# First normalisation, its transposition and the narrow convolution by halves on VectorE, and the stored halves moved later, in an eight-graph GNN stack

## The chip, the core and the metric

The program runs on one core of a Trainium2 chip. A core has TensorE (PE, matrix products and transposes; its weight loads are listed as PEld), VectorE (DVE), ScalarE (ACT), GpSimd (POOL) and queues of DMA. Each engine takes its own instructions in the order in which they are written and waits on semaphores that others raise. The metric is the device time of the whole program, in microseconds (us); lower is better.

## What is computed

Eight graphs (`x` is 8 x 1024 x 128, `adj` 8 x 1024 x 1024) go through four layers, each `x = layernorm(x + layer(x))`:

```
L0: relu(x @ W[:d] + (adj @ x) @ W[d:] + b)
L1: conv1 (1 tap) -> bn -> relu -> conv2 (17 taps) -> bn -> relu(h + x);
    A = exp(-dist(s, s)), s = x @ w_se + b;  x_nmp = A @ relu(x @ w_msg + b);  GRU of both with x
L2: attention with 4 heads: leaky(s_left_i + s_right_j + adj_ij * we), masked, softmax over j, @ h
L3: three hops with adj / rowsum(adj):  sum_k conv_w[k] * adj_norm^k (h W)
```

The change is at the border from L0 to L1: the layernorm of L0, the transposed copy of its result, and conv1. It also moves the traffic by which L3 gets the adjacency matrix back.

## The kernel before

**Tiles.** A graph is 8 tiles (T) of 128 rows. A float32 operand of a product is split into a float16 high part and a float16 rest (`_hi`, `_lo`), and a product is three matmuls (`three`). The adjacency matrix of a graph is transposed on PE and kept in `t_hi`, `t_lo`. L3 of the same graph comes two graphs later, so the two halves are written to DRAM (`keep`, eight DMAs of 512 KB, to `kept_hi`, `kept_lo`) and read back (`reload`, eight more, to `hop_hi`, `hop_lo`) before the first hop.

**What runs at once.** While graph a is in L0 and L1 (`layers`), graph a-1 is in the attention L2, and graph a-2 in L3 (`hops`). `in_order` writes one list of steps and each engine walks through the same list, doing the steps that are its own. `plan` gives each step of `layers` a weight w; the attention of graph a-1 is cut into 64 quarters (half a head each: the scores on DVE, `leaky` and `probs` on ACT, 4 transposes on PE, a copy by ACT, an eighth of a tile's products) and they are dealt out behind the steps in proportion to the weights. SHIFT says by how many steps ACT and DVE come later than PE with their share of a step. The two SHIFT figures of x1T and conv1 are (1, 1). SP issues nearly all DMAs, in the same list, so its queue is blocked while it waits for one of them: the load of the next score tile (`load_e`) waits for DVE's scores, and the copy of `h2` for the last product of the attention.

**Around the change.** For graph a: PE forms the four pieces of the aggregation (`aggregate`, steps agg0 to agg3, two tiles each); DVE adds each piece to `x0` one step later (L1270 to L1276). `norm0` then does all 8 tiles: 8 BN_STATS and 8 BN_AGGR on DVE (`layer_norm`, L1230, L1234), four small operations on POOL (`inv_std(0)`: the variance plus epsilon L637, the power L640, and, for this normalisation alone, minus the mean L646 and its product with the inverse deviation L649), and ACT scales and shifts the 8 tiles (`norm0_b`, L1008). PE transposes the 8 tiles (`x1T`, L724); ACT makes a float32 copy `xT` and then `xT_hi` of 1024 columns each, DVE makes `xT_lo` (L1220); PE does conv1 (six matmuls of 512 columns); ACT makes relu (`fa`, L1034) and `c_hi`, DVE `c_lo`, and with these conv2 begins, 102 matmuls of 512 columns. `s_rows` is two matmuls in float32 (`xT,w_seT`) between conv1 and conv2, and the second needs ACT's copy of the first.

In graph 0 no attention runs beside this, in graph 1 no hops, and after graph 7 `alone` does the steps of the last two graphs.

## Time and profile before

| | us |
|---|---|
| three timed runs, median (lowest to highest) | 2110.39 (2106.07 to 2111.37) |
| the profiled execution, device time | 2109.17 |
| its span in the trace | 2107.4 |
| PE, DVE, ACT, POOL busy | 1607.8, 1328.4, 1266.9, 165.6 |

The profiled execution is 1.2 us below the median. No engine is busy for more than 76% of the span, so the time is made by the places where the engines wait for one another. Each graph from the third on takes some 236 to 239 us: its first statistics start at 483.94, 723.51, 962.39, 1201.38, 1436.16 and 1671.84 us.

### The profile page before, as it was taken

What the parts mean: (1) busy time and instruction counts of PE and PEld (TensorE: products, weight loads), DVE (VectorE), ACT (ScalarE), POOL (GpSimd) and SP (SyncE); (2) the same over time, 40 slices, a digit from 0 to 9 for tenths busy, and PEclk for the clock granted to TensorE, in tenths of its full rate; (3) what the DMA queues carried; (4) which work ended last, traced back from release to release, by engine and by line L of the source; (5) the groups of instructions that cost most, each with busy time, mean ns of one, the idle gap of its engine ahead of it and who ended that gap; (6) DMA issues with size and microseconds to landing.
All of it is one profiled execution on the core that took longest, in us unless ns stands there. A gap on an engine that the chain in (4) does not pass through costs nothing. (4 is left out here: it accounts for less than half of the span.)

```text
span 2107.4 us, 41094 instructions
## 1 busy us (share of the span) xinstructions
PE 1607.8 (76%) x16483; PEld 1150.6 (55%) x16483; DVE 1328.4 (63%) x2993; ACT 1266.9 (60%) x1918; POOL 165.6 (8%) x176
## 2 busy tenths in 40 slices
PE   3685577767987798877987688877988788867854
PEld 2423543464656655555656656555656656645744
DVE  2364457666767576766767576776767576775632
ACT  2232456775577656765677556775577656777730
POOL 0000000001002000011002000011002000030021
PEclk9797788888999799988999799988999799977978
DMA  3201320152003510163003520163003510032020
GB/s 110 101 0 59 122 101 11 60 201 111 22 11 131 181 71 11 51 221 111 12 21 104 207 71 12 51 221 111 15 17 108 204 71 11 21 118 94 22 91 11
DMA packets 57829, 172.69 MB, mean 82 GB/s; under 512 B 7786, under 2 KB 17544, under 8 KB 57512
## 3 DMA queue, kind: packets, MB, share of 16 engines
q1 hardware_dynamic: 55336, 161.68, 21.5%
q0 software_dynamic: 2304, 8.39, 1.1%
q8 instruction: 132, 2.16, 0.4%
q14 instruction: 57, 0.47, 0.1%
HBM read 123.77 MB, written 37.88 MB: 77 GB/s over the span
## 5 line engine op out<-in xcount | busy, mean ns | idle before, releaser
L905 PE MATMUL psum<-ident,work 128*128 128x128 f32 x2048 | 339.0, 306 | 86.5 <-ACT work L991 49.3
L905 PEld LDWEIGHTS psum<-ident,work 128*128 128x128 f32 x2048 | 263.6, 157 | 156.4 <-ACT work L991 67.2
L1133 ACT ACTIVATE work<-work,ebias 128x1024 f32<-128x1024 f32 x256 | 294.1, 1149 | 71.9 <-DVE ebias L1449 71.9
L1127 ACT ACTIVATE work<-work,sl 128x1024 f32<-128x1024 f32 x256 | 292.5, 1150 | 42.8 <-DVE zmax L1432 42.6
L1432 DVE CUSTOM_DVE_ANT_0 work<-escore,sr 128x1024 f32<-128x1024 f32 x256 | 309.7, 1215 | 1.8 <-PE psum L905 1.1
L685 PE MATMUL psum<-vk_hl,hop_hi 128*128 128x128 f16 x3072 | 276.2, 222 | 22.9 <-DVE vk L1516 12.6
L991 ACT ACTIVATE work<-psum 128x1024 f32<-128x1024 f32 (+1 forms) x256 | 225.4, 881 | 109.5 <-PE psum L685 83.7
L685 PE MATMUL psum<-vk_hl,hop_lo 128*128 128x128 f16 x1536 | 269.5, 222 | 0.0
L685 PEld LDWEIGHTS psum<-vk_hl,hop_hi 128*128 128x128 f16 x3072 | 244.1, 100 | 38.0 <-DVE vk L1516 16.0
L637 POOL TENSOR_SCALAR rstd<-mv 128x8 f32<-128x8 f32 x32 | 18.0, 563 | 1861.7 <-DVE mv L1234 1861.7
L1220 DVE TENSOR_TENSOR side<-side 128x512 f16<-128x512 f32 (+1 forms) x144 | 107.7, 748 | 86.0 <-ACT side L991 85.5
L991 ACT ACTIVATE side<-side 128x512 f16<-128x512 f32 x128 | 80.4, 628 | 124.6 <-PE psum L685 91.9
L685 PEld LDWEIGHTS psum<-vk_hl,hop_lo 128*128 128x128 f16 x1536 | 153.2, 100 | 0.0
L749 PE MATMUL psum<-ident,side 128*128 128x128 f32 x512 | 86.8, 312 | 81.4 <-DVE xT_lo L1220 34.1
L685 PE MATMUL psum<-work,h 128*32 128x128 f32 x4096 | 139.5, 294 | 1.1 <-ACT work L991 1.1
L685 PEld LDWEIGHTS psum<-work,h 128*32 128x32 f32 x4096 | 119.6, 119 | 17.0 <-issue 13.5
L685 PE MATMUL psum<-c_hi,w_hi 128*128 128x512 f16 x320 | 125.6, 392 | 2.5 <-issue 2.5
L685 PE MATMUL psum<-c_lo,w_hi 128*128 128x512 f16 x320 | 125.3, 392 | 0.0
L685 PE MATMUL psum<-c_hi,w_lo 128*128 128x512 f16 x320 | 125.1, 391 | 0.0
L1516 DVE SCALAR_TENSOR_TENSOR vk<-psum,rinv,vk 128x128 f32<-128x128 f32 x192 | 58.3, 345 | 105.0 <-PE psum L685 105.0
L991 ACT ACTIVATE t_hi<-psum 128x512 f16<-128x512 f32 x128 | 72.0, 614 | 82.7 <-PE psum L749 82.4
L749 PEld LDWEIGHTS psum<-ident,side 128*128 128x128 f32 x512 | 65.8, 160 | 97.6 <-issue 60.2
(185 smaller groups left out, 3162.2 us busy)
## 6 DMA issues: line engine op xcount, KB each, us to landing
side<-in_adj SPq DMA_DIRECT2D x64, 512.0 KB, 4.9
escore<-in_adj SPq DMA_DIRECT2D x64, 512.0 KB, 4.2
kept_hi<-t_hi SPq DMA_DIRECT2D x32, 512.0 KB, 6.2
kept_lo<-t_lo SPq DMA_DIRECT2D x32, 512.0 KB, 6.2
sr<-kept_rows SPq DMA_DIRECT2D x32, 512.0 KB, 6.4
hop_hi<-kept_hi SPq DMA_DIRECT2D x32, 512.0 KB, 7.5
hop_lo<-kept_lo SPq DMA_DIRECT2D x32, 512.0 KB, 8.7
side<-in_x SPq DMA_DIRECT2D x8, 512.0 KB, 4.0
```

The source lines that it names most:

```text
L637: pool.tensor_scalar(rstd, mv[:, :, 1], LN_EPS, None, ALU.add)\
L685: return pe.matmul(o, lhsT, rhs, start=start, stop=stop)
L749: last = pe.transpose(q[:, col(m)], side[:, ADJ_SLOT[t % 3], col(4 * i + m)], ident[:, :])
L905: last = pe.transpose(q[:, col(j)], zbuf[:, i % H, col(4 * end + j)], ident[:, :])
L991: act.activation(dst, src, ACT.Copy, scale=scale).then_inc(S[name], 1)
L1127: act.activation(zbuf[:, h, :], zbuf[:, h, :], ACT.Prelu, bias=sl2[:, b % 2, t, h:h + 1], scale=1.0, alpha=SLOPE2) .then_inc(S["leaky_made ...
L1133: act.activation(zbuf[:, h, :], zbuf[:, h, :], ACT.Exp, bias=ebias[:, t % 2, h:h + 1], scale=1.0, accum_out=rsum[:, t, h:h + 1]) .then_inc ...
L1220: dve.tensor_tensor(dst, x, y, sub).then_inc(S[name], 1)
L1432: dve.tensor_tensor_reduce(out=zbuf[:, h, :], in0=e, in1=sr[:, h, :], scale=1.0, scalar=-3e38, op0=add, op1=mx, accum_out=zmax[:, t % 2, h ...
L1516: ins = dve.scalar_tensor_tensor(vk[:, t, :], q[:, i * P:(i + 1) * P], rinv3[:, b % 3, t:t + 1], vk[:, t, :], mul, add)
```

## The change

- The normalisation is done in two halves of 4 tiles. The statistics of each piece of the aggregation are taken one piece later (`stats0`), so that only the last ones are left at the end; POOL computes the inverse deviation per half and no shift; DVE applies mean and deviation (`norm0_b`) in place of ACT.
- x1T is two halves in two banks, with two steps; ACT copies `xT_hi` of a half, DVE makes `xT_lo` of it, and the float32 copies `xT` come last, each after the `xT_lo` of its half. conv1 is two halves with a relu, a `c_hi` and a `c_lo` each, all in one step.
- `norm0` of the first half is placed in step agg3, of the second in step sum. The weights of the steps sum to conv1 go from 6.1 to 4.8 together, and so the quarters of the attention between them.
- `reload` moves from the steps adj2 to adj8 to the steps agg0 to x1T, `keep` from conv2_0 to conv2_7 to unit1 to unit8.

```diff
-            + [f"ln{k}_{n}" for k in range(4) for n in ("stats", "mv", "eps", "pow", "neg", "rstd", "done")]}
+            + [f"ln{k}_{n}" for k in range(4) for n in ("stats", "mv", "eps", "rstd", "done")]}
...
-                "x1T": [("rs_made", 0, 4)], "conv1": [("x1T_lo", 0, 1)],
-                "conv2": [("conv1_made", 0, 1)],
+                "x1T_0": [("rs_made", 0, 3)], "x1T_1": [("rs_made", 0, 4)],
+                "conv1_0": [("x1T_f", 0, 1)], "conv1_1": [("x1T_f", 0, 2)],
+                "conv2": [("conv1_made", 0, 2)],
...
+                steps += [(tag, "reload", j) for j, tag in enumerate(
+                    ("agg0", "agg1", "agg2", "agg3", "sum", "norm0", "norm0_b", "x1T"))]
...
-                    then(f"agg{g}", ("aggregate", a, g), w=1)
-                then("sum", w=0.5)
-                then("norm0", ("norm0", a), w=2)
-                then("norm0_b", ("norm0_b", a))
-                then("x1T", ("x1T", a))
-                then("x1T_b", w=0.6)
-                then("conv1", ("conv1", a))
+                    then(f"agg{g}", ("aggregate", a, g), *([("norm0", a, 0)] if g == 3 else []), w=1)
+                then("sum", ("norm0", a, 1), w=0.8)
+                then("norm0", ("norm0_b", a, 0), w=0.8)
+                then("norm0_b", ("norm0_b", a, 1), ("x1T", a, 0), w=0.8)
+                then("x1T", ("x1T", a, 1), w=0.8)
+                then("x1T_b", w=0.8)
+                then("conv1", ("conv1", a, 0), ("conv1", a, 1), w=0.8)
...
-                    if j < 8:
-                        extra = extra + [("keep", a, j)]
...
+                for j in range(8):
+                    units[j + 1].append(("keep", a, j))
...
-                        if 0 <= b - 1 and 3 <= len(weights) <= 10:
-                            parts[-1].append(("reload", b - 1, len(weights) - 3))
...
+            def norm0(a, i):
+                tiles = slice(4 * i, 4 * i + 4)
+                rstd = rstds[:, 0, tiles]
+                wait_apart(pool, (S["ln0_mv"], count("ln0_mv", a, i + 1)))
+                pool.tensor_scalar(rstd, mvs[:, 0, tiles, 1], LN_EPS, None, ALU.add)\
+                    .then_inc(S["ln0_eps"], 1)
+                made(pool, "ln0_eps", a, i + 1)
+                pool.tensor_tensor(rstd, rstd, minus_half[:, 0:4], ALU.pow).then_inc(S["ln0_rstd"], 1)
...
-            def norm0_b(a):
-
-                rstd = rstds[:, 0, :]
-                made(act, "ln0_rstd", a, 1)
-                for t in range(T):
-                    x = x0[:, t, :]
-                    ins = act.activation(x, x, ACT.Identity, bias=shift[:, t:t + 1],
-                                         scale=rstd[:, t:t + 1])
-                ins.then_inc(S["ln0_done"], 1)
...
+            def x1T(a, i):
+                q = wait_full(act, a, f"x1T_{i}")
+                copy(xT_hi[:, i * HALF:(i + 1) * HALF], q, "x1T_hi")
+                if i == 1:
+                    for j in range(2):
+                        made(act, "x1T_lo", a, j + 1)
+                        copy(xT[:, j * HALF:(j + 1) * HALF], slot[f"QA{j}"], "x1T_f")
...
+                if c:
+                    stats0(a, c - 1)
...
+            def norm0(a, i):
+                if i == 1:
+                    stats0(a, 3)
+                    made(dve, "rs_made", a, 4)
+                    dve.reciprocal(rinv3[:, a % 3, :], rinv3[:, a % 3, :]).then_inc(S["rinv_made"], 1)
+                wait_apart(dve, (S["ln0_stats"], count("ln0_stats", a, 2 * i + 2)))
+                for t in range(4 * i, 4 * i + 4):
+                    ins = dve.bn_aggr(mvs[:, 0, t, :], stats[:, t, :])
+                ins.then_inc(S["ln0_mv"], 1)
+
+            def norm0_b(a, i):
+                made(dve, "ln0_rstd", a, i + 1)
+                for t in range(4 * i, 4 * i + 4):
+                    x = x0[:, t, :]
+                    ins = dve.tensor_scalar(x, x, mvs[:, 0, t, 0:1], rstds[:, 0, t:t + 1], sub, mul)
+                ins.then_inc(S["ln0_done"], 1)
```

How the rows stand on the engines is shown for graph 4, from the last piece of the aggregation on. In the names, `work` holds scores and probabilities of the attention (a row `work<-work,sl` is a leaky, `work,rsum<-work,ebias` a probs, `work<-psum` the copy of a transposed head), `side` holds `x0`, and `ISA work,zmax<-escore,sr` is the scores of one head. ACT, before:

```order
L1133 ACTIVATE work,rsum<-work,ebias 128x1024
L1008 ACTIVATE side<-side,shift,rstd 128x128 x8
L991 ACTIVATE work<-psum 128x1024
L1127 ACTIVATE work<-work,sl 128x1024 x2
L1133 ACTIVATE work,rsum<-work,ebias 128x1024
L991 ACTIVATE work<-psum 128x1024
L1133 ACTIVATE work,rsum<-work,ebias 128x1024
L991 ACTIVATE xT<-psum 128x1024
L991 ACTIVATE xT_hi<-psum 128x1024
L1119 ACTIVATE work<-psum 128x512
```

ACT, with the change:

```order
L1138 ACTIVATE work,rsum<-work,ebias 128x1024
L998 ACTIVATE work<-psum 128x1024
L1132 ACTIVATE work<-work,sl 128x1024
L998 ACTIVATE xT_hi<-psum 128x512
L1132 ACTIVATE work<-work,sl 128x1024
L1138 ACTIVATE work,rsum<-work,ebias 128x1024
L998 ACTIVATE xT_hi<-psum 128x512
L998 ACTIVATE xT<-psum 128x512 x2
L998 ACTIVATE work<-psum 128x1024
L1138 ACTIVATE work,rsum<-work,ebias 128x1024
L1036 ACTIVATE fa<-psum,bn_shift,bn_scale 128x512 x2
```

The eight scaling operations are gone from ACT, and the first copy of the transposed features stands after one leaky, where before a copy, two leakys, two probs and another copy stood ahead of it; the float32 copies come behind `xT_hi`. DVE, before:

```order
L1280 RECIPROCAL rinv<-rinv 128x8
L1230 BN_STATS stats<-side 128x6 x8
L1234 BN_AGGR mv<-stats 128x2 x8
L1462 RECIPROCAL rsum<-rsum 128x4
L1467 TENSOR_TENSOR attn<-psum,rsum 128x128
L1470 TENSOR_TENSOR attn<-attn,x 128x128
L1472 SCALAR_TENSOR_TENSOR attn<-attn 128x128
L1474 TENSOR_TENSOR x<-x,attn 128x128
L1432 ISA work,zmax<-escore,sr 128x1024
L1432 ISA zmax 128x1
```

DVE, with the change:

```order
L1295 RECIPROCAL rinv<-rinv 128x8
L1298 BN_AGGR mv<-stats 128x2 x4
L1491 RECIPROCAL rsum<-rsum 128x4
L1496 TENSOR_TENSOR attn<-psum,rsum 128x128
L1499 TENSOR_TENSOR attn<-attn,x 128x128
L1501 SCALAR_TENSOR_TENSOR attn<-attn 128x128
L1503 TENSOR_TENSOR x<-x,attn 128x128
L1305 TENSOR_SCALAR side<-side,mv,rstd 128x128 x4
L1461 ISA work,zmax<-escore,sr 128x1024
L1461 ISA zmax 128x1
L1305 TENSOR_SCALAR side<-side,mv,rstd 128x128 x4
L1461 ISA work,zmax<-escore,sr 128x1024
```

The two halves of the normalisation stand around one head's scores. The last four BN_STATS are in the row just above this piece. PE, before, from the end of the aggregation:

```order
L905 MATMUL psum<-ident,work 128x128 x8
L933 MATMUL psum<-ident,attT 128x128
L905 MATMUL psum<-ident,work 128x128 x16
L724 MATMUL psum<-ident,side 128x128 x8
L905 MATMUL psum<-ident,work 128x128 x8
L685 MATMUL psum<-work,h 32x128 x32
L685 MATMUL psum<-xT_hi,w_hi 128x512
```

PE, with the change:

```order
L912 MATMUL psum<-ident,work 128x128 x8
L940 MATMUL psum<-ident,attT 128x128
L912 MATMUL psum<-ident,work 128x128 x8
L782 MATMUL psum<-ident,side 128x128 x4
L912 MATMUL psum<-ident,work 128x128 x4
L782 MATMUL psum<-ident,side 128x128 x4
L912 MATMUL psum<-ident,work 128x128 x4
L690 MATMUL psum<-xT_hi,w_hi 128x512
```

The first half is transposed after 16 of the attention's transposes, not after 24; of the work between the aggregation and conv2, four transposes (one quarter) come behind the start of conv2 in the new order, and eight transposes and the products `work,h` go from ahead of conv1 to behind it.

## Rows read from the trace of the kernel before

**Rows 1.** Page, part 1: busy us, share of the span, instructions

```profile
PE 1607.8 (76%) x16483; PEld 1150.6 (55%) x16483; DVE 1328.4 (63%) x2993; ACT 1266.9 (60%) x1918; POOL 165.6 (8%) x176
```

**Rows 2.** Stretches: us, PE, PEld, DVE, ACT, POOL busy, PEclk, DMA share, GB/s

```profile
77.90:99.30 21.40, 7.60 (x19) 2.82 (x20) 4.91 (x20) 7.95 (x13) 2.39 (x4) 0.60 0.00 0
267.50:296.00 28.50, 15.00 (x118) 9.34 (x115) 13.84 (x38) 21.35 (x33) 3.45 (x4) 0.76 0.43 166
...
962.10:989.30 27.20, 13.59 (x117) 8.96 (x117) 15.24 (x56) 20.62 (x32) 7.54 (x6) 0.79 0.24 84
...
1671.50:1699.00 27.50, 14.84 (x119) 9.58 (x119) 15.33 (x57) 20.93 (x33) 7.82 (x6) 0.75 0.25 89
```

**Rows 3.** DVE's timeline, graph 4: start us, us, instructions, [idle before <- releaser]

```profile
961.67 0.43 DVE L1276 SCALAR_TENSOR_TENSOR side<-c_lo,side 128x256 f32<-128x256 f32 x1
...
962.39 1.59 DVE L1230 BATCH_NORM_STATS2 stats<-side 128x6 f32<-128x128 f32 x8
964.13 0.85 DVE L1234 BATCH_NORM_AGGREGATE mv<-stats 128x2 f32<-128x6 f32 x8
...
966.32 1.22 DVE L1432 CUSTOM_DVE_ANT_0 work<-escore,sr 128x1024 f32<-128x1024 f32 x1
...
980.30 1.23 DVE L1220 TENSOR_TENSOR xT_lo<-psum,xT_hi 128x1024 f16<-128x1024 f32 x1 [11.21 <-ACT xT_hi L991]
...
987.97 1.22 DVE L1220 TENSOR_TENSOR c_lo<-fa,c_hi 128x1024 f16<-128x1024 f32 x1
...
992.48 2.13 DVE L1245 TENSOR_SCALAR x<-x,mv,rstd 128x128 f32<-128x128 f32 x8
```

**Rows 4.** POOL's timeline, graph 4

```profile
965.19 0.24 POOL L637 TENSOR_SCALAR rstd<-mv 128x8 f32<-128x8 f32 x1 [39.30 <-DVE mv L1234]
965.51 1.77 POOL L640 TENSOR_TENSOR rstd<-rstd,minus_half 128x8 f32<-128x8 f32 x1
967.48 1.31 POOL L646 TENSOR_SCALAR mv<-mv 128x8 f32<-128x8 f32 x1 [0.20 <-POOL rstd L640]
...
985.20 1.57 POOL L637 TENSOR_SCALAR rstd<-mv 128x8 f32<-128x8 f32 x1 [16.13 <-DVE mv L1234]
986.86 2.73 POOL L640 TENSOR_TENSOR rstd<-rstd,minus_half 128x8 f32<-128x8 f32 x1
```

**Rows 5.** ACT's timeline, graph 4

```profile
969.11 3.18 ACT L1008 ACTIVATE side<-side,shift,rstd 128x128 f32<-128x128 f32 x8 [3.37 <-POOL shift L649]
...
978.35 1.01 ACT L991 ACTIVATE xT<-psum 128x1024 f32<-128x1024 f32 x1
...
980.72 0.59 ACT L991 ACTIVATE work<-psum 128x512 f32<-128x512 f32 x1
```

**Rows 6.** PE's timeline, graph 4

```profile
973.25 1.12 PE L905 MATMUL psum<-ident,work 128*128 128x128 f32 x4 [6.81 <-ACT work L991]
...
978.14 1.95 PE L685 MATMUL psum<-work,h 128*32 128x128 f32 x64
...
982.96 0.60 PE L905 MATMUL psum<-ident,work 128*128 128x128 f32 x4
...
986.91 1.04 PE L685 MATMUL psum<-xT,w_seT 128*64 128x512 f32 x2 [2.35 <-ACT side L1051]
...
989.29 0.59 PE L685 MATMUL psum<-c_hi,w_hi 128*128 128x512 f16 x1 [0.17 <-issue]
...
994.66 0.66 PE L940 MATMUL psum<-ident,x 128*128 128x128 f32 x4 [0.57 <-DVE x L1245]
```

**Rows 7.** Stretches as in rows 2: read-back, gap, conv2

```profile
930.00:940.00 10.00, 7.02 (x83) 5.44 (x73) 6.60 (x15) 8.31 (x14) 0.00 (x0) 1.00 0.87 294
...
972.00:977.00 5.00, 3.36 (x15) 2.96 (x16) 0.00 (x0) 5.00 (x7) 0.00 (x0) 0.50 0.00 0
...
1010.00:1020.00 10.00, 10.00 (x115) 6.13 (x114) 8.74 (x11) 7.60 (x12) 0.00 (x0) 1.00 0.01 2
```

**Rows 8.** SP's queue, graph 4

```profile
960.70 1.28 SPq L564 DMA_DIRECT2D kept_hi<-t_hi  x1
986.15 0.33 SPq L599 DMA_DIRECT2D escore<-in_adj  x1
```

**Rows 9.** Page, part 6: median us from issue to landing

```profile
hop_lo<-kept_lo SPq DMA_DIRECT2D x32, 512.0 KB, 8.7
```

More of the change, by code:

```diff
@@ L77, in gnn_stack_kernel @@
         "l0": [f"l0_{c}" for c in range(4)],
-        "conv": ["x1T", "conv1", "conv2"],
+        "conv": ["x1T_0", "x1T_1", "conv1_0", "conv1_1", "conv2"],
         "side": ["s_0", "s_1", "nsqr_0", "nsqr_1", "msg_0", "msg_1"],
@@ L93, in gnn_stack_kernel @@
             "nmp": "QA0", "turn1": "QA", "sl": "R1", "rows": "R1", "att": "R0", "hops": "R2"}
+    BANK |= {f"{use}_{i}": f"QA{i}" for use in ("x1T", "conv1") for i in range(2)}
     BANK |= {f"adj{j}": THREE[j % 3] for j in range(2 * T)}
@@ L157, in gnn_stack_kernel @@
         rstds = sb("rstd", [P, 4, T])
-        shift = sb("shift", [P, T])
         fa = sb("fa", [P, N])
@@ L315, in gnn_stack_kernel @@
         SHIFT = {"project": (1, 1), "x0T": (1, 1), "aggregate_in": (1, 1), "adjacency": (0, 1),
-                 "aggregate": (0, 1), "norm0_b": (0, 0), "x1T": (1, 1), "conv1": (1, 1), "s_rows": (1, 1),
+                 "aggregate": (0, 1), "norm0_b": (0, 0), "norm0": (0, 0), "x1T": (1, 1), "conv1": (1, 1), "s_rows": (1, 1),
                  "s_sum": (0, 1), "s_parts": (0, 0), "s_sides": (0, 0), "conv2": (0, 1), "conv2_b": (0, 1),
@@ L407, in alone @@
                 then("start", w=17)
-                for tag in hops(c):
+                for tag in ("agg0", "agg1", "agg2", "agg3", "sum", "norm0", "norm0_b", "x1T"):
+                    then(tag, w=0)
+                for tag in list(hops(c))[:-8]:
                     then(tag, w=1.3)
@@ L770, in aggregate, with conv1 @@
                 fill_done(last, f"l0_{c}")
-            def x1T(a):
-                both(a, "ln0_done")
-                transposed(a, "x1T", x0)
-            def conv1(a):
-                both(a, "x1T_hi", "x1T_lo")
-                q = may_fill(pe, a, "conv1")
-                for i in range(2):
-                    last = three(q[:, half(i)], w_hi[:, W_CONV1, :], w_lo[:, W_CONV1, :],
-                                 xT_hi[:, half(i)], xT_lo[:, half(i)])
-                fill_done(last, "conv1")
+            def x1T(a, i):
+                made(pe, "ln0_done", a, i + 1)
+                q = may_fill(pe, a, f"x1T_{i}")
+                for j in range(4):
+                    last = pe.transpose(q[:, col(j)], x0[:, 4 * i + j, :], ident[:, :])
+                fill_done(last, f"x1T_{i}")
+            def conv1(a, i):
+                made(pe, "x1T_hi", a, i + 1)
+                made(pe, "x1T_lo", a, i + 1)
+                q = may_fill(pe, a, f"conv1_{i}")
+                fill_done(three(q, w_hi[:, W_CONV1, :], w_lo[:, W_CONV1, :],
+                                xT_hi[:, half(i)], xT_lo[:, half(i)]), f"conv1_{i}")
             def conv2(a, c):
@@ L1025, in aggregate_in, with x1T, conv1 @@
                 copy(y_hi[:, :, 0:D], by_tile(q[:, :]), "y_hi_made", scale=1 / WS)
-            def x1T(a):
-                halves_of(a, "x1T", xT_hi, xT)
-            def conv1(a):
-                q = wait_full(act, a, "conv1")
-                if a:
+            def x1T(a, i):
+                q = wait_full(act, a, f"x1T_{i}")
[4 more added lines that the diff above has]
+                        copy(xT[:, j * HALF:(j + 1) * HALF], slot[f"QA{j}"], "x1T_f")
+            def conv1(a, i):
+                q = wait_full(act, a, f"conv1_{i}")
+                if a and i == 0:
                     act.wait_ge(S["h2_copied"], 16 * a)
-                act.activation(fa[:, :], q[:, :], ACT.Relu, bias=bn_shift[:, 0:1],
+                act.activation(fa[:, i * HALF:(i + 1) * HALF], q, ACT.Relu, bias=bn_shift[:, 0:1],
                                scale=bn_scale[:, 0:1]).then_inc(S["conv1_made"], 1)
-                made(act, "conv1_made", a, 1)
-                copy(c_hi[:, inner], fa[:, :], "c_hi_made")
+                if i == 1:
+                    for j in range(2):
+                        made(act, "conv1_made", a, j + 1)
+                        copy(c_hi[:, PAD + j * HALF:PAD + (j + 1) * HALF],
+                             fa[:, j * HALF:(j + 1) * HALF], "c_hi_made")
             def conv2_b(a):
```

51 lines of the change are left out of this document (25 added, 26 removed).

## Prediction

> **What bounds the kernel now.** I read the page first: the busiest engine, PE, works 76% of the span [rows 1], so time is lost where engines wait. Next I took the list of waits by engine and releaser, and looked for one that recurs once a graph: DVE waits 11.21 us for ACT's `xT_hi` [rows 3]. Then I cut out, for each graph, the stretch from the last addition into `x0` to the first matmul of conv2, and read it engine by engine for graph 4. It takes 21.4 us in graph 0, some 22 us of its 28.5 in graph 1 (that stretch is cut with some margin), and 27.2 to 28.4 us in graphs 2 to 7, of which graph 4 and graph 7 are shown; PE works 13.6 of the 27.2 [rows 2]. The reader should see one chain there. The last sum ends at 962.1. DVE takes 8 statistics and 8 aggregates until 965.0 [rows 3]. POOL's four operations end at 969.1 [rows 4]. ACT, which has waited 3.4 us, scales 8 tiles until 972.3 [rows 5], and behind it stands the copy for which PE has been idle 6.8 us [rows 6]. ACT is then full: from 972 to 977 it works 5.00 of 5.00 us [rows 7], with attention ahead of the transposed features, which it copies only at 978.35 [rows 5], though PE had them by 976.1. `xT_lo` comes at 980.3, `c_lo` at 987.97 [rows 3], conv2 at 989.29 [rows 6]. The granted clock of PE is 0.50 from 972 to 977, its lower level (1.2 GHz), after the stretch without work [rows 7]. Once conv2 runs, PE is busy 10.00 of 10.00 us at clock 1.00 [rows 7]: there PE is the bound.
>
> **The gap in a graph with attention.** I walk through the new order with durations of graph 4 (halves of merged rows).
> DVE: two of the four remaining statistics are of the third piece, two of the fourth: 4 x 0.20 = 0.8 (half of 1.59), then 4 aggregates at 0.4 (half of 0.85) [rows 3], done at 963.6 with the semaphore between, for 965.0 before.
> POOL: 0.24 + 1.77 [rows 4] gives the inverse deviations at 965.9; 1.31 + 0.20 for the shift are gone. The first half's were made during the aggregation.
> DVE has its attention tail meanwhile (1.5 us up to 965.1; before, the same tail ended at 966.3, ahead of the scores [rows 3]), then normalises 4 tiles in 1.1 (half of the 2.13 that eight such operations take on `x` [rows 3]) until 966.2, scores of a head 1.22 [rows 3] until 967.5, and the second half until 968.6; the next scores end at 969.8.
> PE transposes the first half from 966.2, the second from 968.6, each 1.1 us at the low clock (the rate of the 1.12 in [rows 6]).
> ACT has neither the 3.18 us of scaling nor the wait. Its leaky needs the scores of 967.5, so the first `xT_hi`, 0.6 like other copies of 512 columns [rows 5], runs at 968.7. Then leaky (to 970.9) and probs (972.1), the second `xT_hi` until 972.6. DVE makes `xT_lo` until 973.4 while ACT makes the first `xT`; the second `xT` ends at 974.0. The new wait of ACT is for `xT_lo`; behind it stand a copy, a probs and the relu, and it costs 0.2.
> PE starts conv1 at 973.3, and at the low clock its six matmuls last until 975.9. Eight transposes and a tile's products (1.95 [rows 6]) that stood ahead of conv1 before now follow it, until 979.4. ACT has the relus and `c_hi` at 978.7, DVE `c_lo` at 979.5 (two halves of about 0.7 for 1.22 [rows 3]).
> So PE is late next, not `c_lo`: the first `s_rows` lasts until 980.5, ACT copies it by 981.1, the second (1.04 [rows 6]) until 982.2, four transposes 0.6 [rows 6]. **conv2 starts at 982.8 for 989.3: 6.5 us earlier.**
>
> **What is given back.** One quarter of attention, four transposes, leaves the gap and lands in the PE-bound stretch: 0.60 [rows 6] + 1.95/8 = 0.8 us. The wait of 0.57 before the transposes of `x` [rows 6] may go, and the first five matmuls of conv2, 0.4 apart where later ones are 0.2 apart, may find the clock already up: up to 1.1 us more. I leave that in the range. Net: 6.5 - 0.8 = **5.7 us a graph**.
>
> **What else changes.** ACT's halved operations pay 2 x 0.59 for 1.00 [rows 5] four times: +0.7 against -3.18; both lie in the walk. DVE gains 2.15 us of work a graph in a stretch where it worked 15.2 of 27.2 us [rows 2], so idle time hides it; were that cover gone, it would cost its 2.15.
>
> **Stores and read-backs.** Each is 8 x 512 KB per graph, about 14 us at the 294 GB/s of the read-back's stretch [rows 7]. The read-backs leave the adjacency stage, where DMA is 0.87 busy [rows 7], but I found PE's waits for adjacency tiles there to be small in the list of waits, so nothing is gained. They take the stores' places in the gap (the DMA share there is 0.24 over the stretch [rows 2]); in SP's new order all eight stand ahead of the score load that blocks SP until 986.15 [rows 8], so they are issued by some 963 and land by some 977; the first hop comes in the last part of conv2, over 30 us later. The stores go later, into a stretch in which DMA is 0.01 busy [rows 7]. Bounds: 0.5 us a graph either way, an estimate: half a tenth on each of ACT's some ten activations of 1024 columns while DMA runs; I take 0, since the same DMA leaves another place.
>
> **Graphs 0 and 1.** In graph 0 the chain is bare: POOL 2.39 and ACT's scaling [rows 2, 5] are all on it. The walk gives: second statistics 79.6, POOL 81.8, second half normalised 83.0, transposed 84.2, `xT_hi` 84.8, `xT_lo` 85.5, conv1 done 88.1 at the low clock (the stretch's mean is 0.60 [rows 2]), `s_rows` with ACT's copy between 91.8, conv2 at 92.0 for 99.3: 7.3 us. Graph 1 has attention and no hops, and gives up the same quarter; its chain is shorter, I take 5.
>
> **Sum.** 6 x 5.7 + 7.3 + 5 = 46.5 us from 2109.2 of the profiled execution, 2062.7; its own time is 1.2 below the median of the runs shown, so 2063.9 by the median. Forecast **2064**.
>
> **Rival A: POOL is held by DVE.** A one-operand operation of POOL takes 0.24 in one place, 1.31 and 1.57 in others, and the power 1.77 or 2.73, where DVE runs scores or one-operand passes at that time [rows 4]. Now DVE waits for POOL with attention queued behind it on DVE. Price: (1.57 - 0.24) + (2.73 - 1.77) = 2.3 us a graph, 8 x 2.3 = 18: 2082. Against: for the second half, POOL starts while DVE does its two-operand tail, as at 965.19, when it took 0.24 [rows 4]. The Trainium skill (SBUF — State Buffer, "SBUF: two separate sides") says the port pair that VectorE shares with GpSimd is an exclusive lock, held for a whole instruction. By that rule a held POOL pays 2.3 us; the long rows agree, and the 0.24 beside the tail is a case that escapes it.
>
> **Rival B: the attention fills the gap anyway.** ACT works 20.6 of the 27.2 us [rows 2]. If its work, not the chain, sets the length, only its own relief counts: 3.18 - 0.7 = 2.5 us a graph, 20 in all: 2090. Against: ACT waits 3.4 us there [rows 5] and DVE 11.2 [rows 3].
>
> **Rival C, slower: the first hop waits for the read-back.** The last read-backs stand close behind the copy of `h2` and a score load, on which SP can be blocked (25 us between the two rows of [rows 8]). It decides if the last pair gets behind the next blocked load, issued in the last part of conv2: then PE waits for the rest, 8 us (about the 8.7 us of a piece from issue to landing [rows 9]), in seven graphs: 56 - 46 = 10 slower, 2120. Against: the order has them ahead of that load.
>
> **Rival D: the halves gain more.** If `c_lo` at 979.5 sets the start and the clock stays up, 9.8 + 1.1 - 0.8 = 10 us a graph: 2030.
>
> **How the numbers follow.** Forecast, 2045 to 2078: 0.58. A: 0.13. B: 0.11. C: 0.05. D: 0.06. No change, because another wait behind conv2 takes the gain (each stage runs on its own chain): 0.07. The likeliest is 2064. To leave no more than 2 in 10 out I take in A, B nearly, and the nearer part of D: 2036 to 2091. About 0.3%, 6 us, is what a measurement can tell from no change. Faster: 0.58 + 0.13 + 0.11 + 0.06 = 0.88, less 0.02 for parts of B that come to nothing: 0.86; same 0.08; slower 0.06.
>
> **What would show it.** In the new profile: the stretch from last sum to conv2 at some 21 us in graphs 2 to 7 and 14 in graph 0; DVE's wait of 11.2 gone or under 4; POOL's pair for the second half at 2.0, not 4.3; conv2 released by PE's own queue, not by `c_lo`; no PE wait for `hop_hi`. It is wrong if the stretch shrinks and the period from graph to graph (236 to 239 us) doesn't, or if DVE's wait for `rstd` shows in the list.

## The result, and the profile after

| | us | ratio to before, 95% interval |
|---|---|---|
| before, median of 4 runs beside it | 2110.88 (2106.07 to 2116.88) | |
| changed, median of 4 runs | 2028.14 (2024.71 to 2029.06) | 0.9611 [0.9593, 0.9629] |
| forecast | 2064, range 2036 to 2091 | |

The change is faster, as forecast, but by 82.7 us and not by 46.5; the time lies below the range. The profiled execution took 2028.6 us, its span is 2026.8, so 80.6 us less than the span of before. PE works 21 us less and DVE 20 more than in [rows 1].

Page of the changed kernel, part 1:

```profile
PE 1586.4 (78%) x16483; PEld 1144.9 (56%) x16483; DVE 1348.1 (67%) x3073; ACT 1243.4 (61%) x1886; POOL 163.9 (8%) x176
```

The same stretches as [rows 2], from the start of the last addition into `x0` to the first matmul of conv2, in graphs 0, 1, 4 and 7 (us, then PE, PEld, DVE, ACT, POOL busy, PEclk, DMA share, GB/s):

```profile
77.86:91.14 13.28, 6.80 (x19) 2.33 (x19) 6.39 (x23) 5.44 (x9) 1.41 (x2) 0.74 0.00 0
261.19:281.42 20.23, 12.83 (x111) 7.25 (x110) 13.38 (x40) 15.94 (x24) 3.00 (x3) 0.83 0.09 28
924.21:944.15 19.94, 13.88 (x115) 8.77 (x114) 16.42 (x56) 16.04 (x26) 4.13 (x4) 0.74 0.44 161
1600.03:1620.16 20.13, 13.73 (x116) 8.60 (x114) 16.26 (x56) 16.04 (x26) 4.12 (x4) 0.75 0.43 154
```

Measured alike, the four stretches of before are 21.73, 26.25, 27.62 and 27.42 us, and 27.4 to 27.7 in all of graphs 2 to 7 (the prediction cut them with some margin: 27.2 to 28.4). The rows inside graph 4, first DVE's, which answer to [rows 3] (start us, us, instructions, [idle before <- releaser]):

```profile
924.55 0.87 DVE L1288 BATCH_NORM_STATS2 stats<-side 128x6 f32<-128x128 f32 x4
...
925.57 0.38 DVE L1298 BATCH_NORM_AGGREGATE mv<-stats 128x2 f32<-128x6 f32 x4
...
927.29 1.11 DVE L1305 TENSOR_SCALAR side<-side,mv,rstd 128x128 f32<-128x128 f32 x4
928.32 1.22 DVE L1461 CUSTOM_DVE_ANT_0 work<-escore,sr 128x1024 f32<-128x1024 f32 x1
...
929.46 1.11 DVE L1305 TENSOR_SCALAR side<-side,mv,rstd 128x128 f32<-128x128 f32 x4
...
934.54 0.69 DVE L1225 TENSOR_TENSOR xT_lo<-psum,xT_hi 128x512 f16<-128x512 f32 x1 [1.96 <-ACT xT_hi L998]
...
939.79 1.29 DVE L1225 TENSOR_TENSOR c_lo<-fa,c_hi 128x512 f16<-128x512 f32 x2 [1.10 <-ACT c_hi L998]
```

POOL's, which answer to [rows 4]; the first pair belongs to the first half and is off the path:

```profile
919.82 1.66 POOL L653 TENSOR_SCALAR rstd<-mv 128x4 f32<-128x4 f32 x1 [29.21 <-DVE mv L1298]
921.57 2.10 POOL L656 TENSOR_TENSOR rstd<-rstd,minus_half 128x4 f32<-128x4 f32 x1
926.15 0.23 POOL L653 TENSOR_SCALAR rstd<-mv 128x4 f32<-128x4 f32 x1 [2.48 <-DVE mv L1298]
926.46 1.22 POOL L656 TENSOR_TENSOR rstd<-rstd,minus_half 128x4 f32<-128x4 f32 x1
```

PE's, which answer to [rows 6], up to the start of conv2:

```profile
928.46 1.11 PE L782 MATMUL psum<-ident,side 128*128 128x128 f32 x4 [1.72 <-DVE side L1305]
...
930.63 1.12 PE L782 MATMUL psum<-ident,side 128*128 128x128 f32 x4 [0.21 <-DVE side L1305]
...
935.14 0.59 PE L690 MATMUL psum<-xT_hi,w_hi 128*128 128x512 f16 x1 [2.54 <-ACT xT L998]
...
940.75 1.07 PE L690 MATMUL psum<-xT,w_seT 128*64 128x512 f32 x2
942.69 1.04 PE L690 MATMUL psum<-xT,w_seT 128*64 128x512 f32 x2 [0.86 <-ACT side L1056]
943.66 0.66 PE L912 MATMUL psum<-ident,work 128*128 128x128 f32 x4
944.15 0.38 PE L690 MATMUL psum<-c_hi,w_hi 128*128 128x512 f16 x1
```

The 11.2 us for which DVE waited are now 1.96, POOL's four operations for the path are two, and the last thing ahead of conv2 is PE's own queue: `c_lo` is ready at 941.1, PE comes to conv2 at 944.15. But conv2 itself is shorter too, since its matmuls start at once 0.2 us apart, where in before the first five were 0.4 apart (PEclk 0.78 over the first 5 us). The first 5 us of conv2, before and changed:

```profile
989.29:994.29 5.00, 4.80 (x14) 1.51 (x14) 3.11 (x10) 3.85 (x6) 0.29 (x1) 0.78 1.02 413
```

```profile
944.15:949.15 5.00, 4.82 (x26) 2.35 (x24) 3.82 (x13) 2.44 (x5) 0.00 (x0) 1.00 0.13 52
```

**Where the time came from.** I cut both traces at ten marks in each graph and took the differences; this is worked out from the timelines, and the sum with the start and the tail is the 80.6 us of the spans.

| stretch | us gained, graphs 0 to 7 | of that, graph 4 |
|---|---|---|
| last sum to conv2 (the gap) | 60.1 | 7.7 |
| conv2 | 10.4 | 0.9 |
| last unit of the GNN (its last gate on DVE, L1409) to the norm applied behind it (L1250) | 9.8 | 1.8 |
| last adjacency tile to last sum (the aggregation) | 7.3 | 2.2 |
| all the rest, with start and tail | -7.0 | |

The cuts are at rows, and a row can hold two operations, so a sum of a stretch is good to some 0.6 us. The line of graph 4 runs from its last sum to the last sum of graph 5, so its aggregation is that of graph 5.

The period from graph to graph, 235 to 240 us before, is 225.1 to 225.3 in all of graphs 2 to 6.

### The profile page after: what moved, and what is told of

The parts are those of the page before. It is cut to its first block and busy times, and to the rows that moved or that the text cites. A ratio compares the mean times of both kernels' runs of the same rounds, so it can differ in the third digit from the quotient of the medians.

```text
span 2026.8 us, 41190 instructions
## 1 busy us (share of the span) xinstructions
PE 1586.4 (78%) x16483; PEld 1144.9 (56%) x16483; DVE 1348.1 (67%) x3073; ACT 1243.4 (61%) x1886; POOL 163.9 (8%) x176
## 5 line engine op out<-in xcount | busy, mean ns | idle before, releaser
L912 PE MATMUL psum<-ident,work 128*128 128x128 f32 x2048 | 333.8, 303 | 50.3 <-ACT work L1138 28.6
L690 PE MATMUL psum<-vk_hl,hop_hi 128*128 128x128 f16 x3072 | 282.8, 225 | 19.6 <-DVE vk L1545 9.3
L998 ACT ACTIVATE work<-psum 128x1024 f32<-128x1024 f32 (+1 forms) x256 | 225.3, 880 | 115.1 <-PE psum L690 97.0
L690 PE MATMUL psum<-vk_hl,hop_lo 128*128 128x128 f16 x1536 | 276.0, 225 | 0.0
L690 PEld LDWEIGHTS psum<-vk_hl,hop_hi 128*128 128x128 f16 x3072 | 248.7, 101 | 36.7 <-DVE vk L1545 13.1
L1225 DVE TENSOR_TENSOR side<-side 128x512 f16<-128x512 f32 (+1 forms) x144 | 107.8, 749 | 81.2 <-ACT side L998 80.6
L690 PE MATMUL psum<-work,h 128*32 128x128 f32 x4096 | 134.8, 287 | 1.1 <-ACT work L998 1.1
L642 POOL TENSOR_SCALAR rstd<-mv 128x8 f32<-128x8 f32 x24 | 12.0, 501 | 1430.2 <-DVE mv L1239 1430.2
L690 PEld LDWEIGHTS psum<-work,h 128*32 128x32 f32 x4096 | 115.5, 116 | 15.1 <-issue 12.2
L690 PE MATMUL psum<-c_hi,w_hi 128*128 128x512 f16 x320 | 121.5, 380 | 0.0
```

The costliest lines, as they stand in the source:

```text
L642: pool.tensor_scalar(rstd, mv[:, :, 1], LN_EPS, None, ALU.add)\
L690: return pe.matmul(o, lhsT, rhs, start=start, stop=stop)
L912: last = pe.transpose(q[:, col(j)], zbuf[:, i % H, col(4 * end + j)], ident[:, :])
L998: act.activation(dst, src, ACT.Copy, scale=scale).then_inc(S[name], 1)
L1225: dve.tensor_tensor(dst, x, y, sub).then_inc(S[name], 1)
```

## The experiments

The weights of a step set how many quarters of attention are dealt out behind it. In the tables "gap" is the stretch from last sum to conv2 in graph 4, "all gaps" what the eight gaps gain over before by the traces. Each ratio is to before run in the same round; the medians of before in these rounds lie between 2106.97 and 2113.96 us, so small differences are taken from ratios.

### Only the stores and read-backs moved, and everything but them

```diff
+                steps += [(tag, "reload", j) for j, tag in enumerate(
+                    ("agg0", "agg1", "agg2", "agg3", "sum", "norm0", "norm0_b", "x1T"))]
-                    if j < 8:
-                        extra = extra + [("keep", a, j)]
+                for j in range(8):
+                    units[j + 1].append(("keep", a, j))
```

> The kernel before with the stores and the read-backs moved as in the change, and nothing else: the same order of every other step. Theory: the DMA traffic is hidden in either place, so the 20 us that the change gained outside the gap (the stretch from the last sum of x0 to conv2) are not its doing: 2110 us, within 5. Rival: the read-backs held up the adjacency stage and the aggregation, and the stores held up the gap; then this alone gives most of the 20 us, 2090 us, with the stretch from the last t_lo to the last sum falling from 20.0 to 17.8 us in graphs 3 and 4.

> The changed kernel with the stores and the read-backs where they were before; the halves, the normalisation on VectorE and the new weights stay. Theory: within 5 us of the changed kernel, 2028 us. Rival (the traffic counts): 2048 us, and the stages outside the gap go back to their old lengths.

Before with this alone: 2108.85 us, ratio 1.0007 [0.9997, 1.0016]. The changed kernel without it: 2029.88, ratio 0.9632 [0.9617, 0.9647], against 0.9611 [0.9593, 0.9629] with it. Moving 8 MB of traffic per graph is worth nothing that these runs resolve, from either side. The SP queue of the changed kernel shows the placing that the prediction read out of the order: the last read-back of the group goes ahead of the score load that blocks SP.

```profile
925.22 0.39 SPq L577 DMA_DIRECT2D hop_lo<-kept_lo  x1
942.26 31.96 SPq L604 DMA_DIRECT2D escore<-in_adj  x2
974.32 1.39 SPq L569 DMA_DIRECT2D kept_hi<-t_hi  x1
```

### The weights, the engine and the halves apart

Four kernels: before with the new weights; the changed kernel with the old weights; before with the normalisation whole but on DVE and without POOL's shift, with new and with old weights.

```diff
-                then("sum", w=0.5)
-                then("norm0", ("norm0", a), w=2)
-                then("norm0_b", ("norm0_b", a))
-                then("x1T", ("x1T", a))
-                then("x1T_b", w=0.6)
-                then("conv1", ("conv1", a))
+                then("sum", w=0.8)
+                then("norm0", ("norm0", a), w=0.8)
+                then("norm0_b", ("norm0_b", a), w=0.8)
+                then("x1T", ("x1T", a), w=0.8)
+                then("x1T_b", w=0.8)
+                then("conv1", ("conv1", a), w=0.8)
```

```diff
+            def norm0_b(a):
+                made(dve, "ln0_rstd", a, 1)
+                for t in range(T):
+                    x = x0[:, t, :]
+                    ins = dve.tensor_scalar(x, x, mvs[:, 0, t, 0:1], rstds[:, 0, t:t + 1], sub, mul)
+                ins.then_inc(S["ln0_done"], 1)
```

> The kernel before with nothing changed but the weights of the six steps from sum to conv1 (6.1 in sum before, 4.8 now), so that one quarter of the attention goes from the adjacency's step y to adj2, one comes ahead of the aggregation instead of behind its first piece, and one leaves the gap. Theory: the gain outside the gap is mostly this dealing: the stretch from the last t_lo to the last sum falls from 20.0 to 17.9 us in graphs 3 and 4, since four transposes fill PE's wait at its start, and the whole gains 10 to 25 us, 2085 to 2100. Rival: the dealing costs the 0.8 us a graph that the prediction gave it and nothing else changes: 2110 to 2116 us.

> The changed kernel with the old weights on the six steps from sum to conv1 (0.5, 2, 1, 1, 0.6, 1), so that the attention's quarters are dealt as before the change. Theory: the gap keeps most of its gain, the stages outside it lose the 20 us: 2045 to 2055 us. Rival: the halves and VectorE make the whole gain, wherever the quarters stand: 2028 us, within 5.

> The kernel before with the new weights and with the normalisation applied by VectorE, all eight tiles at once; POOL makes no shift; the statistics, x1T and conv1 stay whole. Against the weights alone (2093 us, gap 29.2 us in graph 4). Theory: the normalisation on VectorE and the halves share the gain: 3 us off the gap (0.5 of POOL, 1.0 of the scaling, 1.5 as ACT's copy need not stand behind it), 26 us, 2068 us. Rival: VectorE alone makes nearly all of it, by freeing ACT: gap 20 to 22 us, 2030 to 2045 us. Other rival: without the halves VectorE's wait for POOL holds the scores behind it, and nothing is gained: 2090 us.

> The kernel before with the normalisation applied by VectorE, all eight tiles at once, and nothing else: old weights, no halves. Theory: the gap goes from 27.6 to about 25 us, 2088 us. Rival (halves and weights are needed for any gain, since ACT is full between 969 and 981 us in the kernel before): 2105 to 2110 us.

| kernel | weights | us | ratio | gap | all gaps |
|---|---|---|---|---|---|
| before | new | 2093.13 | 0.9932 [0.9917, 0.9946] | 29.2 | -9.3 |
| whole, on DVE | old | 2083.00 | 0.9888 [0.9861, 0.9915] | 24.1 | 24.2 |
| whole, on DVE | new | 2077.17 | 0.9855 [0.9841, 0.9870] | 25.0 | 13.4 |
| halves, on DVE (changed) | old | 2068.65 | 0.9819 [0.9801, 0.9837] | 23.3 | 34.7 |
| halves, on DVE (changed) | new | 2028.14 | 0.9611 [0.9593, 0.9629] | 19.9 | 60.1 |

The parts don't add up. "Halves" stands for all that the change does beside the weights and the move to DVE: the statistics one piece earlier, x1T and conv1 in halves, and the float32 copies last; these were not run apart. The halves bring 14 us with the old weights and 49 with the new; the new weights bring 15 us to before, 6 to the whole normalisation on DVE and 41 to the halves. The gaps hold most of this: with the old weights the halves gain them 10.5 us over the whole on DVE, with the new weights 46.7. Two expectations missed: with the old weights the changed kernel was to keep most of the gain of its gaps and take 2045 to 2055 us, but the gaps lose 25 us; and the whole on DVE with new weights took 2077 and not 2068.

Why the new weights lengthen the gap of before: a quarter's tail now stands on DVE ahead of the statistics, and scores follow them, so that POOL works beside DVE's scores. POOL and ACT of before with new weights, graph 4, where the last sum starts at 951.62:

```profile
956.11 1.01 POOL L637 TENSOR_SCALAR rstd<-mv 128x8 f32<-128x8 f32 x1 [37.75 <-DVE mv L1234]
957.20 2.49 POOL L640 TENSOR_TENSOR rstd<-rstd,minus_half 128x8 f32<-128x8 f32 x1
...
960.47 3.18 ACT L1008 ACTIVATE side<-side,shift,rstd 128x128 f32<-128x128 f32 x8 [5.91 <-POOL shift L649]
```

The pair takes 3.6 us where it took 2.1 in [rows 4], and ACT waits 5.9 us for 3.4. This is the mechanism of rival A, seen in another kernel than the one it was meant for.

Why the old weights cost the halves 3.3 us of gap: the rows of the changed kernel with old weights, ACT and PE, where the last sum starts at 940.21.

```profile
947.35 0.60 PE L782 MATMUL psum<-ident,side 128*128 128x128 f32 x4
...
950.20 0.57 ACT L998 ACTIVATE xT_hi<-psum 128x512 f16<-128x512 f32 x1
...
952.71 0.59 ACT L998 ACTIVATE xT_hi<-psum 128x512 f16<-128x512 f32 x1
...
952.78 3.64 PE L690 MATMUL psum<-work,h 128*32 128x128 f32 x64
956.36 0.61 PE L690 MATMUL psum<-xT_hi,w_hi 128*128 128x512 f16 x1
```

The second half is transposed by 948.0, but ACT comes to it at 952.71, behind the first copy, another copy and a probs; and PE has a tile's products ahead of conv1, 3.64 us at the low clock, and starts it 16.2 us after the sum, against 10.9 in the changed kernel, where that work comes behind conv1. So halving a chain pays most where each engine's list has the half next in line.

### A still lighter gap, and the first s_rows earlier

```diff
-                then("sum", ("norm0", a, 1), w=0.8)
+                then("sum", ("norm0", a, 1), w=0.5)
...
-                then("conv1", ("conv1", a, 0), ("conv1", a, 1), w=0.8)
+                then("conv1", ("conv1", a, 0), ("conv1", a, 1), w=0.5)
```

> The changed kernel with weights of 0.5 in place of 0.8 on the six steps from sum to conv1, so that one or two more quarters leave the gap. Theory: a quarter in the gap costs more than one beside conv2 or the units, as the old and new weights differ by 40 us of 2069: 2 to 3 us a graph less, 2005 to 2015 us. Rival: the gap has no more cover to lose; PE then idles and conv2 only gets longer: 2028 to 2040 us.

2060.48 us, ratio 0.9769 [0.9751, 0.9787]: 32 us slower than the changed kernel, where the theory had it 13 to 23 faster. In graph 4 the gap is 1.3 us shorter (18.7), but the stretch behind conv2 takes 10.7 us for 7.9 and that from the last unit to the statistics of the norm 16.3 for 13.2. Fewer quarters in the gap put more into stretches in which PE is the bound.

```diff
-                then("conv1", ("conv1", a, 0), ("conv1", a, 1), w=0.8)
-                then("s0", ("s_rows", a, 0), w=0.5)
+                then("conv1", ("conv1", a, 0), ("conv1", a, 1), ("s_rows", a, 0), w=0.8)
+                then("s0", w=0.5)
```

> The changed kernel with the first of the two s_rows matmuls directly behind conv1, ahead of the eight transposes and the products, so that ACT's copy of it and the second one no longer stand between attention and conv2. Theory: in the changed kernel the last thing before conv2 is this pair (940.75 to 944.15 us), not c_lo (done 941.0), so the gap shrinks by 1 to 2 us in every graph, 2015 to 2020 us. Rival: conv2 is PE-bound and its own stage only takes over the work that was ahead of it: 2028 us, within 3.

2026.38 us, ratio 0.9610 [0.9594, 0.9626]: no difference that can be told, and not the theory's 2015 to 2020. In graph 4 the gap is 0.6 us shorter and conv2 0.4 longer; in graphs 6 and 7 the aggregation took 19.6 us in place of 17.8.

### One quarter ahead of the aggregation

The new weights also move one quarter of graphs 2 to 7 from step agg0, behind the first aggregation, to adj8, ahead of it. First the changed kernel with that quarter back, then before with that quarter alone.

```diff
+                    if 1 <= b < B - 1:
+                        for tag, more in (("adj8", -1), ("agg0", 1)):
+                            quarters[len(quarters) - len(tags) + tags.index(tag)] += more
```

> The changed kernel; in graphs 2 to 7 one quarter of attention goes from step adj8 back to step agg0, where it stood before the change; everything else stays. Theory (the dealing matters through the clock of the aggregation): with 8 instead of 12 transposes between the last adjacency tile and the first aggregation, PE waits some 1.8 us there, its first 7 us of aggregation run at a granted clock near 0.63, and the stretch from the last t_lo to the last sum takes 19.8 to 20.1 us instead of 17.8: 6 x 2.1 = 13 us, 2041. Rival (only the gap behind the last sum counts): under 3 us, 2028 to 2031.

> The kernel before; in graphs 2 to 7 one quarter of attention goes from step agg0 to step adj8, nothing else. Theory: the aggregation stretch of graphs 2 to 4 falls from 20.0 to 17.8 us, that of graphs 5 to 7 (18.3) hardly: 3 x 2.1 + 3 x 0.4 = 7.5 us less, some 2101. Rival: the quarter is worth nothing where it stands, 2108.

With it back: 2042.49 us, ratio 0.9672 [0.9648, 0.9697], 14 us lost. Alone in before: 2098.96, ratio 0.9938 [0.9913, 0.9962], 13 us gained by ratio. The first is what the theory gave (2041); the second is more than its 2101, since conv2 and the adjacency stage gained some microseconds too: of the 12.8 us gained in the trace the aggregations of graphs 2 to 7 hold 8.1. The aggregation of graph 6 in the changed kernel, its first 7 us and the whole:

```profile
1356.98:1363.98 7.00, 6.70 (x99) 6.42 (x98) 3.63 (x9) 6.41 (x8) 0.00 (x0) 0.93 0.11 46
1356.98:1374.80 17.82, 17.52 (x305) 16.88 (x304) 11.53 (x34) 10.38 (x15) 2.18 (x2) 0.97 0.19 62
```

The same with the quarter back:

```profile
1367.70:1374.70 7.00, 5.75 (x65) 5.47 (x64) 3.44 (x9) 4.69 (x6) 0.00 (x0) 0.66 0.11 43
1367.70:1387.45 19.75, 18.50 (x304) 17.86 (x303) 11.52 (x33) 10.39 (x15) 2.18 (x2) 0.88 0.17 55
```

PE's queue at that place, changed and with the quarter back:

```profile
1355.56 2.66 PE L912 MATMUL psum<-ident,work 128*128 128x128 f32 x12
1358.52 0.22 PE L690 MATMUL psum<-y_hi,t_hi 128*128 128x129 f16 x1 [0.30 <-DVE t_lo L1222]
```

```profile
1366.09 1.91 PE L916 MATMUL psum<-ident,work 128*128 128x128 f32 x8
1369.25 0.27 PE L694 MATMUL psum<-y_hi,t_hi 128*128 128x129 f16 x1 [1.25 <-DVE t_lo L1226]
```

With 12 transposes PE waits 0.30 us for the last `t_lo`, with 8 it waits 1.25, and the aggregation then runs its first part at the lower level of the clock (0.66 granted over 7 us, between the 0.5 of 1.2 GHz and the 1.0 of 2.4 GHz) and takes 1.9 us more. The clock doesn't follow from the wait alone: in graph 5 of the kernel with the quarter back the same code got 0.94 and took 18.4 us. Nor does the quarter make it sure. Counted over graphs 2 to 7 in the traces of all kernels here, with 8 transposes at that place the aggregation took 19.8 us or more in 19 of 36 cases and 18.2 to 18.4 in the others; with 12 it took 17.8 to 18.3 us in 57 of 60 cases, and 19.6 in three (two of them with the early `s_rows` above), where 0.61 was granted over the first 7 us; with 16, in the last kernel below, 17.8 to 18.1 in all six.

The way back is not the whole loss: the aggregations hold 10.3 of the 14.1 us between the two spans. In the same traces the gap of that kernel is also 1.1 us longer a graph, and the units are 1.1 shorter; the rest lies between the norm and the end of the adjacency stage.

### Both halves turned together

```diff
-                then("norm0_b", ("norm0_b", a, 1), ("x1T", a, 0), w=0.8)
-                then("x1T", ("x1T", a, 1), w=0.8)
+                then("norm0_b", ("norm0_b", a, 1), w=0.8)
+                then("x1T", ("x1T", a, 0), ("x1T", a, 1), w=0.8)
```

> The changed kernel with both halves of x1T in one step, behind the second half of the normalisation; normalisation, copies and conv1 are still in halves, the weights are unchanged. Theory (the halves gain by letting one half be transposed and copied while the other is normalised): the first xT_hi comes behind a leaky and a probs instead of behind one leaky, the gap grows by 1.0 to 1.5 us, 8 to 12 us in all, 2038. Rival (where the transposed half stands among the attention's pieces is what the halves are worth): the gap goes back to 23 to 25 us, 2055 or more.

2032.25 us, ratio 0.9624 [0.9597, 0.9651]: 3 to 4 us lost. The gap of graph 4 grew as the theory said and more, from 19.9 to 21.9 us, but its period stayed at 225.4 us: stages in which no instruction differs took other times. The units took 1.0 us less, the stretch from the norm to the adjacency stage 1.6 more, and the adjacency stage of graph 5 2.4 less. That stage, changed and with the halves turned together:

```profile
1103.66:1131.72 28.06, 18.70 (x174) 15.77 (x173) 17.45 (x32) 20.70 (x34) 5.10 (x7) 0.77 0.75 275
```

```profile
1107.14:1132.77 25.63, 16.80 (x177) 14.72 (x176) 17.27 (x33) 20.65 (x34) 4.96 (x7) 0.90 0.83 298
```

The granted clock is 0.90 for 0.77, and 2.4 us come back, of which 1.6 had been lost just ahead. What decides it there, with the same instructions, is open.

### The dealing up to conv2 and behind it, apart

Quarters are dealt by the sum of the weights so far, so the lighter gap also moves many later quarters: at more than half of the steps from conv2_0 to row0 one fewer has been done. Three kernels deal the quarters up to conv2 by one set of weights and those from conv2_0 on by the other, with a list of corrections for each graph:

```diff
+                    if 0 <= b < B - 1:
+                        for tag, more in corrections[b]:
+                            quarters[len(quarters) - len(tags) + tags.index(tag)] += more
```

For "new up to conv2", based on before, the list of a steady graph is one quarter more in adj2, adj8, agg3 and conv2_0 and one less in y, agg0, norm0 and norm0_b. For "new behind conv2" it takes one from conv2_0 and gives it back at conv2_12, takes one from conv2_13 and gives it back at unit0, and so on, the last one from row0 to row1. The third is the changed kernel with the old dealing from conv2_0 on, so one more in conv2_0.

> The kernel before; ahead of conv2 the quarters of attention stand as before, from conv2_0 on they stand as in the changed kernel (one fewer so far at most of the steps, the difference made good by step row1). Theory (the displaced quarter does not stay in the PE-bound stretch behind the gap: every later one moves up by one, and the PE-bound stages from conv2 to the gates hold one fewer): the gap stays at 27.5 us, and per steady graph conv2 falls by 0.9, the stretch to the first unit by 0.8, that from the last unit to the norm by 1.8, less 0.8 that the transposition of x takes back: 2.7 x 6 = 16 us less, 2092. The prediction's picture (one quarter is worth 0.8 us wherever PE is the bound, nothing beyond): 2108.

> The kernel before; up to conv2 the quarters stand as in the changed kernel, from conv2_0 on as before, so that the displaced quarter really lands at the start of conv2. Theory: the gap grows to 29.2 us as with the new weights whole, conv2 takes 0.9 more, the aggregation of graphs 2 to 4 loses its 2.2 us: 6 x (1.6 + 0.9) - 3 x 2.2 - 3 x 0.4 = 7 slower, 2115. Rival (the new weights gain by what they do up to conv2): 2100 or less.

> The changed kernel; from conv2_0 on the quarters stand as in the kernel before, up to there as changed: the displaced quarter lands at the start of conv2, as the prediction had it. Theory: the gap stays at 19.9 us, conv2 to norm grow by 0.9 + 0.8 + 1.8, the transposition of x gives 0.9 back: 2.6 x 6 = 16 us, 2044. The prediction's picture (this placing is the whole change): 0.8 x 6 = 5 us, 2033.

| kernel | us | ratio | gap | conv2 | last unit to norm | aggregation |
|---|---|---|---|---|---|---|
| before | | | 27.6 | 37.5 | 19.7 | 20.0 |
| new behind conv2 | 2102.98 | 0.9978 [0.9968, 0.9989] | 27.6 | 37.5 | 17.9 | 18.3 |
| new up to conv2 | 2100.79 | 0.9964 [0.9950, 0.9978] | 29.2 | 36.6 | 19.7 | 17.8 |
| changed, old behind conv2 | 2041.16 | 0.9680 [0.9662, 0.9699] | 19.8 | 36.6 | 19.7 | 17.8 |
| changed | 2028.14 | 0.9611 [0.9593, 0.9629] | 19.9 | 36.6 | 17.9 | 17.8 |

The columns are graph 4, the aggregation is that of graph 5 behind it; "new behind conv2" has aggregations of 19.8 to 20.1 us in graphs 3, 4 and 7. Its expectation of 2092 missed: the 1.8 us between last unit and norm came (some 10 us in the eight graphs), but conv2 didn't get shorter, and the stretches from the norm to the adjacency stage gave some 9 us back; 4 us are left. The second expectation, slower, missed with its sign: a quarter more at the start of conv2 cost nothing, since conv2 fell by 0.9 us with it. Its first 5 us in that kernel:

```profile
985.75:990.75 5.00, 4.82 (x26) 2.35 (x24) 3.73 (x13) 2.44 (x5) 0.00 (x0) 1.00 0.99 389
```

The clock is 1.00, where before had 0.78, with a DMA share of 0.99, so it is not the moved traffic that keeps it up. What shortens conv2 is the dealing ahead of it. The third, 2041 for an expected 2044, confirms that on top of the change the later dealing is worth some 13 us (14 by ratio); its trace, of the lowest of its four runs, shows 6.5 us of them.

### The early s_rows with one more quarter ahead of the aggregation

```diff
-                then("conv1", ("conv1", a, 0), ("conv1", a, 1), w=0.8)
-                then("s0", ("s_rows", a, 0), w=0.5)
+                then("conv1", ("conv1", a, 0), ("conv1", a, 1), ("s_rows", a, 0), w=0.8)
+                then("s0", w=0.5)
...
+                        for tag, more in (("adj8", 1), ("agg0", -1)):
+                            quarters[len(quarters) - len(tags) + tags.index(tag)] += more
```

> The changed kernel with the first s_rows right behind conv1 and, in graphs 2 to 7, one quarter more in step adj8 and one less in agg0. Theory: graphs 6 and 7 of the run with the early s_rows, whose aggregation fell to the lower clock (19.7 us), come back to 17.8, and the gap keeps its 0.6 us: 2022. Rival: a quarter more ahead of the aggregation only delays it, 2030 or more.

2022.55 us (2017.97 to 2024.57), ratio 0.9574 [0.9543, 0.9604]. The aggregation takes 17.8 to 18.1 us in every graph and the gap 19.1, as expected, and its profiled span is 6.8 us below that of the changed kernel. It is the fastest kernel here; its interval still overlaps that of the changed one at its edge, and the two did not run side by side.

## Why the prediction was right and wrong

**What bounds the kernel: right.** The chain of last sum, POOL, scaling, ACT's queue and conv1 was the place: 60 of the 81 us come from the gap.

**The walk through the gap: right in order, short in size.** From the start of the last sum, graph 4:

| event | walk | measured |
|---|---|---|
| aggregates done | 1.9 | 1.7 |
| inverse deviations | 4.2 | 3.5 |
| first, second half normalised | 4.5, 6.9 | 4.2, 6.4 |
| conv1 starts | 11.6 | 10.9 |
| first `s_rows` ends | 18.8 | 17.6 |
| conv2 starts | 21.1 | 19.9 |

Each engine did what the walk said, and PE's own queue, not `c_lo`, came last. The mis-sized terms are POOL's power, 1.22 us on four columns where the walk kept 1.77, and the work behind conv1, which ended 6.7 us after conv1's start and not 7.2. It makes 7.7 us for 6.5 in graph 4, 8.5 for 7.3 in graph 0, 6.0 for 5 in graph 1: 60.1 for 51.3 in all.

**"What is given back": wrong, the step that failed.** It took the displaced quarter at its own cost, 0.8 us a graph in a PE-bound stretch, and every stage outside the gap as it was. By the traces conv2 gained 10.4 us where the step had it lose 4.8, the stretch from last unit to norm 9.8, the aggregation 7.3, less 7.0 elsewhere: 25 us together against the forecast. The step did name conv2's first five matmuls with up to 1.1 us and left them in the range; they were in fact at the full clock. It missed two things that the order of the new kernel could show: that a quarter had come ahead of the aggregation, where PE waits for a tile, and that from conv2 on more than half of the steps stand one quarter further back. What that does to the stretch from last unit to norm is only in part clear. In graph 4 it holds 32 of the attention's transposes in both kernels, so PE has no quarter less there; DVE has two heads' scores there for three, and six of the gates' own matmuls come ahead of its start. The stretch behind it, up to the transposed `x`, has two heads' scores for one and takes 8.6 us for 7.4.

**The weights as a part of their own: not priced.** The walk was made on the new order and so held them in the gap, but nowhere else. Without them the change is worth 38 us by its ratio (0.9819), with them 82 (0.9611).

**Stores and read-backs, more work on DVE: right.** No PE wait for `hop_hi` shows, and stores and read-backs come to nothing by two runs. DVE's 20 us more stand in idle time.

**The rivals.** A didn't happen: DVE's wait for the shared inverse deviation is 0.7 us in the whole trace, one time, and the pair of the second half took 0.23 and 1.22 us beside the attention's tail. But the reason that the prediction gave, that a two-operand operation lets POOL pass, is wrong. The first half's power, off the path, took 2.10 us, and what stood on DVE when it began at 921.57 was a two-operand operation too, only a long one. In graph 0, without attention, the same power took 1.03:

```profile
76.66 1.03 POOL L656 TENSOR_TENSOR rstd<-rstd,minus_half 128x4 f32<-128x4 f32 x1
```

```profile
921.48 1.28 DVE L1447 SCALAR_TENSOR_TENSOR escore<-escore,rowc,padv 128x1024 f32<-128x1024 f32 x1
...
926.43 0.29 DVE L1499 TENSOR_TENSOR attn<-attn,x 128x128 f32<-128x128 f32 x1
```

Behind the operation of 1.28 us the power loses 1.07 us, behind that of 0.29 us it loses 0.19. The 2.73 of [rows 4] also began beside that long operation, 1.06 over the 1.67 of graph 0 (81.49 in before). That agrees with the Trainium skill (SBUF — State Buffer, "SBUF: two separate sides"), by which the port pair that VectorE shares with GpSimd is held for a whole instruction: what saves the second half is that the tail's instructions are short.

B is out: the gap fell by more than ACT's relief. C did not come. D's time, 2030, was met, but only in part by its mechanism: `c_lo` did not set the start, so the gap gained 7.7 us and not 9.8. Its other condition held, as conv2's first matmuls found the clock at 1.00, though conv1 had run partly at the low level, as the walk took it:

```profile
934.00:941.00 7.00, 5.86 (x79) 3.86 (x80) 5.21 (x21) 6.01 (x11) 2.69 (x2) 0.70 0.01 2
```

The rest of what D's figure would need came from the dealing, which no rival named.

**The range** was made of one stage's bounds. It held nothing for the stages that the dealing reaches.

## What to carry to other kernels

Where work is dealt out in proportion to weights, a change of a few weights moves work in every stage: compare the whole dealing before and after, and ask of each stage whether PE waits in it or bounds it, before pricing what is displaced. Split a chain into halves together with the work around it, since the split paid 14 us with the old dealing and 49 with the new. Look for filler just ahead of a dense stretch of matmuls: there one quarter covered a wait, made a start at the low clock rare, and was worth 13 to 14 us. And set a stage's time beside its clock before explaining it, also where none of its instructions changed.
